# Gathers of a graph aggregation written out with constant addresses, their row numbers read from the sorted list

### What is the reference?

```python
x = x + _L0_gnn_ref(xn, ...) + _L0_mix_ref(xn[None], ...)[0]
x = x + _L0_ffn_ref(...)[0]
x = x + _L1_gnn_ref(xn, src, dst, ...) + _L1_mix_ref(xn[None], ...)[0]
x = x + _L1_ffn_ref(...)[0]

def _L0_gnn_ref(h, W, b, a_src, a_dst, row, col):
    hW = h @ W + b
    s = hW @ a_src.T
    d = hW @ a_dst.T
    for head in range(HEADS):
        e = leaky_relu(s[row, head] + d[col, head], 0.2)
        m = segment_max(e, row, num_segments=N)
        ex = exp(e - m[row])
        den = segment_sum(ex, row, num_segments=N)
        alpha = ex / den[row]
        outs.append(segment_sum(alpha[:, None] * hW[col], row, num_segments=N))
```

### Which lines change?

GpSimd's loop over turns is written out for all 208 steps. Its gathers read their row numbers from the sorted list at a constant address, and wait for the buffer alone. The ring `st_idx`, ScalarE's copies into it and their semaphore are gone.

```diff
-        st_idx = sb("st_idx", [P, STEP_RING, KT], I32)
...
         @block.gpsimd
         def _(pool):
-            def gather(turn, r, first):
-                j = turn * STEP_RING + r
-                pool.wait_ge(idx_staged, j + 1)
-                if not first:
+            for j in range(STEPS):
+                if j >= STEP_RING:
                     pool.wait_ge(scaled, j - (STEP_RING - 1))
                 pool.nop(nofuse=True)
                 for k in range(KT):
-                    pool.indirect_dma_start(got[:, r, k, :], None, table,
-                                            bass.IndirectOffsetOnAxis(ap=st_idx[:, r, k:k + 1], axis=0))\
-                        .then_inc(gathered[r], 16)
-            for r in range(STEP_RING):
-                gather(0, r, True)
-            with pool.Fori(1, TURNS) as turn:
-                for r in range(STEP_RING):
-                    gather(turn, r, False)
+                    pool.indirect_dma_start(got[:, j % STEP_RING, k, :], None, table,
+                                            bass.IndirectOffsetOnAxis(ap=g.col_idx[:, j * KT + k:j * KT + k + 1], axis=0))\
+                        .then_inc(gathered[j % STEP_RING], 16)
...
         @block.scalar
         def _(act):
-            def stage_idx(turn, r):
-                nc.scalar.copy(st_idx[:, r, :], g.col_idx[:, ds((turn * STEP_RING + r) * KT, KT)]).then_inc(idx_staged, 1)
-
...
             def one_turn(turn, first, last):
                 for r in range(STEP_RING):
-                    if not last:
-                        stage_idx(turn + 1, r)
...
-            for r in range(STEP_RING):
-                stage_idx(0, r)
             weigh(0, 0, True)
             all_turns(act, one_turn)
```

More of the change, by code:

```diff
@@ L518, in stage_aggregate @@
         high, peak = (ps_s[:, BEHIND + P + k * KT * 4:BEHIND + P + (k + 1) * KT * 4].rearrange("p (k c) -> p k c", c=4) for k in range(2))
-        idx_staged, hot_ready, hot_t_ready = sem("idx_staged"), sem("hot_ready"), sem("hot_t_ready")
+        hot_ready, hot_t_ready = sem("hot_ready"), sem("hot_t_ready")
         spread_in = [sem(f"spread_in{r}") for r in range(SPREAD_RING)]
```

### What did one profiled run look like?

The page is one execution under the profiler, slowest core; times in us unless marked ns, Lnnn a source line. Parts: engine busy times, 40 slices in busy tenths (PEclk is TensorE's granted clock), DMA queues, the critical chain, the costliest instruction groups (busy, mean ns, idle before and its releaser), DMA issues. The chain is left out here.

```text
span 9104.0 us, 101550 instructions
## 1 busy us (share of the span) xinstructions
PE 5381.1 (59%) x21422; PEld 3790.7 (42%) x21423; DVE 4449.3 (49%) x9058; ACT 1747.3 (19%) x4668; POOL 3466.5 (38%) x3762
## 2 busy tenths in 40 slices
PE   1165555555555555429865555555565555599999
PEld 1154444344434443316533333333344434366666
DVE  8945555555545554632354444444444444553333
ACT  4122212121212221302230000000111111153332
POOL 0035445454554455142234444444554545420000
PEclk7577777777777777559976666666666666699999
DMA  5021111111111111132253333333333333310000
GB/s 98 3 67 39 39 37 39 37 39 37 39 36 38 37 40 36 37 118 65 82 151 86 86 86 85 84 86 87 103 101 96 98 96 96 100 37 7 7 7 28
DMA packets 422675, 566.51 MB, mean 62 GB/s; under 512 B 136167, under 2 KB 278658, under 8 KB 422454
## 3 DMA queue, kind: packets, MB, share of 16 engines
q0 software_dynamic: 143392, 306.68, 13.8%
q1 hardware_dynamic: 279190, 258.75, 10.4%
HBM read 487.52 MB, written 77.61 MB: 62 GB/s over the span
## 5 line engine op out<-in xcount | busy, mean ns | idle before, releaser
L563 POOL DMA_INDIRECT got<-table,st_idx x3328 | 3167.5, 952 | 3206.2 <-DVE weighted L701 1260.0
L635 PE MATMUL ps_sum<-weighted,hot 128*128 128x260 f32 x6656 | 2319.6, 508 | 2484.3 <-DVE acc L709 1747.9
L635 PEld LDWEIGHTS ps_sum<-weighted,hot 128*128 128x128 f32 x6656 | 1611.4, 255 | 3067.0 <-DVE acc L709 1775.1
L709 DVE TENSOR_TENSOR acc<-acc,ps_sum 128x260 f32 x1664 | 707.1, 425 | 3186.5 <-DMA y_rows<-y_e,home_e 1265.4
L701 DVE TENSOR_TENSOR weighted<-got,ps_weight 128x2048 f32<-128x2048 f32 x416 | 949.0, 2281 | 24.6 <-issue 20.3
L594 ACT ACTIVATE ps_weight<-z 128x32 f32<-128x32 f32 x416 | 83.6, 201 | 4199.4 <-DVE z L689 3099.7
L622 PE MATMUL ps_score<-score_split,hot_t 128*128 x3328 | 241.6, 188 | 458.2 <-DVE z L689 229.9
L660 DVE TENSOR_TENSOR hot<-ps_score,row_loc 128x1024 f32<-128x1024 f32 x416 | 506.8, 1218 | 7.5 <-issue 0.2
L3068 DVE SCALAR_TENSOR_TENSOR x_res<-ps_yf,comb,x_res 128x256 f32 x392 | 189.7, 484 | 638.9 <-PE ps_yf L2976 638.9
L622 PEld LDWEIGHTS ps_score<-score_split,hot_t 128*128 128x128 bf16 x3328 | 197.8, 105 | 682.1 <-issue 661.9
L2956 PE MATMUL ps_hf<-acc,ws_f 128*128 (+2 forms) x896 | 348.4, 542 | 6.0 <-ACTq L3003 6.0
(11 more groups left out here) (496 smaller groups left out, 7108.4 us busy)
## 6 DMA issues: line engine op xcount, KB each, us to landing
spread<-row_list SPq DMA_DIRECT2D x416, 256.0 KB
got<-table,st_idx POOLq DMA_INDIRECT x3328
xin_e<-slots_in SPq DMA_DIRECT2D x108, 128.5 KB
slots_in<-nought SPq DMA_DIRECT2D x1, 13824.0 KB
gate_xin<-ball_rows SPq DMA_DIRECT2D x99, 128.0 KB
got_y_e<-y_rows SPq DMA_DIRECT2D x10, 896.0 KB
table<-row_e SPq DMA_DIRECT2D x50, 130.0 KB
ball_rows<-xt SPq DMA_DIRECT2D x10, 640.0 KB
```

Of the source, the lines that this page charges most:

```text
L563: pool.indirect_dma_start(got[:, r, k, :], None, table, bass.IndirectOffsetOnAxis(ap=st_idx[:, r, k:k + 1], axis=0))\
L635: last = nc.tensor.matmul(ps_g[:, p % 2, 0:AW], hot[:, r % 2, k, :], weighted[:, r % 2, k, :], start=(k == 2 * p), stop=(k == 2 * p + 1))
L709: nc.vector.tensor_tensor(acc[:, ds(b * AW, AW)], acc[:, ds(b * AW, AW)], ps_g[:, p % 2, 0:AW], ALU.add).then_inc(added, 1)
```

### How long did it take before?

| what | us |
| --- | --- |
| median of 3 runs (lowest, highest) | 9040.47 (9039.12, 9062.6) |
| profiled execution, its own time | 9105.86 |
| span of the profiled execution | 9104.0 |
| first aggregation, 565 to 3712 us: PE, DVE, ACT, POOL busy | 1701.96, 1673.53, 614.79, 1586.76 |
| second aggregation, 4690 to 7923 us: PE, DVE, ACT, POOL busy | 1755.00, 1428.44, 300.72, 1569.62 |

### What was expected?

No engine was taken as full: a loop of GpSimd's gathers and VectorE's multiply and accumulation bounds the aggregations. Savings of about 100 us (second) and 40 us (first) gave 9040 - 140 = 8900 us, range 8650 to 9130 us.

### Did it help?

Slower: a run takes 2.8% more time than it did.

The changed kernel took 9307.52 us (median, 9298.39 to 9320.75) against 9050.81 us of the kernel before on the same chip: a ratio of 1.0278, with a 95% interval of 1.026 to 1.0296. It is slower by 2.8%. The profiled execution has a span of 9308.5 us, 204.5 us over the one before. The profiled execution of the kernel before was 55 us longer than the median of its runs, so the two profiles show 52 us less of the loss than the medians (256.7 us).

The account below looks back on a forecast made before the run.

Parts of the forecast that it names:

- the effect on the first aggregation: First aggregation, GpSimd's 75 waits for ScalarE's copies: removing them saves 40 us, since late gathers also let VectorE through sooner.
- The loop that the prediction described: Both aggregations: VectorE's multiply releases the next gathers, its accumulation waits behind them; a pair of steps has about 20 us of gathers.
- One reading in it: Second aggregation, L709: VectorE's next accumulation starts only some 2 us after the last gather (6052.28 to 6054.09).
- The sum for the second aggregation: Second aggregation: about 1.6 us of copy delay at each of 65 waits goes away, about 100 us saved.
- The gathers kept their length: GpSimd's gathers in the aggregations: each keeps its 0.95 us after the change.
- the written-out code: GpSimd's written-out gathers: their code should be fetched ahead; no time was given for it.
- The prediction's own rival: Accumulations at L709: longer gather bursts add 20 waits of about 9 us, 9220 us; slower by over 0.3% had chance 0.23.

### Why was the prediction wrong?

**The step that failed** is the effect on the first aggregation. The prediction took it as 40 us faster, reckoning that a late gather there also let VectorE slip through sooner and so gave back part of the gain. It became 301 us slower (3147 to 3448 us). The term was worked out from one step of the second aggregation, in which the copy cost 1.6 us, and the lateness was taken as GpSimd's loss. The wait for ScalarE's copies had been pacing GpSimd: its starts from idle in the first aggregation came 4.2 us after the multiply that freed the buffer, and 0.8 us without the wait. With the copies and that wait put back alone, and the gathers still written out with constant addresses, the kernel took 9034.7 us, 0.9983 of the time before.

**The main cause of the measured outcome** is that without this wait the gathers of two steps join into one burst of 16, and behind the second multiply VectorE stands still until the burst has drained (101 of 104 times in the changed kernel's first aggregation). In the first aggregation 40 bursts of 16 gathers became 99; a multiply during which a gather started was followed by 15.0 us of standing instead of 7.9, in 104 steps instead of 130. That is 1564 us against 1024. Its other waits shrank, and all its waits before accumulations there together grew by 322 us (1399 to 1722), beside 301 us of length. Before the change, too, a burst of 8 had cost 5.2 us and one of 16 10.3 us; that bursts of 16 cost 15.3 us after it is not explained. The counterproof: with a wait added so that a step's gathers start only after VectorE's first accumulation behind the multiply, most bursts had 8 gathers, the waits before accumulations in the whole kernel fell from 3382 to 2211 us, and the kernel took 8155.07 us, 10% below the kernel before. Whether the shorter bursts or their later place did more was not parted.

**The loop that the prediction described was right in its order**: gathers, multiply, a wait of VectorE before its accumulations while the gathers run. One reading in it was not. The prediction had the next accumulation start some 2 us after the last gather, at 6054.09; but in that pair of steps of the kernel before, whose second multiply ended at 6039.70 and whose last gather at 6052.28, an accumulation had started already in the middle of the burst:

```profile
6046.30 0.43 DVE L709 TENSOR_TENSOR acc<-acc,ps_sum 128x260 f32 x1 [6.60 <-DMA y_rows<-y_e,home_e]
```

So a burst slows VectorE, and does not always hold it to its end. **The sum for the second aggregation was about right**: 100 us saved was forecast. 95 us were measured between the two profiles (3233 to 3138 us), and 59 us against the kernel with copies and wait put back (3216 to 3157 us from first gather to last multiply). Most of its bursts, 88 of 118, had 16 gathers already. **The gathers kept their length**, 0.952 and 0.950 us, and the written-out code cost nothing that can be measured.

**The prediction's own rival was the true one, wrongly priced.** It forecast longer bursts, and gave them 20 more waits of 9 us, 9220 us. In the first aggregation the waits of over 9 us before an accumulation rose from 34 to 100, and they were of 15.5 us on average; the shorter waits there fell from 898 to 170 us in total, which the rival did not count. The range ended at 9130 us, below its own rival's price, so it left that case out.

**What holds VectorE** was not asked in the prediction. I took it for the register reads of the block list: with those reads left out 3084 of 3382 us of waits before the accumulations stayed, and with the list on another partition the time was 9304.86 us. What the runs show is wider. In a stage where GpSimd issued 96 gathers and no engine waited for another, ScalarE took 4.2 us instead of 0.32 for a turn of a loop of one copy, and TensorE one matmul per 2.8 us instead of 0.027, with each copy still 191 ns long. During a long run of gathers these engines start their next instruction late, and VectorE's unseen ones (waits, register work) presumably too; that fits the 281 us saved in the one run that left out its register reads. Through which part of the chip the gathers do this stays open. ScalarE's turns still took about 4 us between 684 and 697 us, when the gathers were over and no DMA packet moved, and the profile has no packet of instruction fetching from 571 to 709 us; so neither the transfers nor such fetches account for it, as far as they are recorded.

The Trainium skill, page "Perfetto Trace Analysis", section "Summary: the profiler window per engine type", says that a record of VectorE or ScalarE leaves out decoding and the time in the queues. The trace agrees: the copy's record is 191 ns with and without gathers, and the delay is seen only as idle time with no releaser. The Trainium skill, page "SBUF — State Buffer", section "SBUF: two separate sides", allows contention on the engines' side only at the ports that VectorE and GpSimd share, where TensorE and ScalarE never wait. By that rule the delay of TensorE (2.8 us) and ScalarE (4.2 us) is no contention for these ports. No run here shows whether it is.

### What carries over to other kernels?

A wait that looks useless because its engine is off the critical path may be pacing a producer; before removing it, ask what the producer will run into when it starts at once. Look at how long the runs of GpSimd's gathers are, not only at their total, and start each run behind the consumer's sensitive stretch: one more wait made the changed kernel 12% faster, and 10% faster than the kernel before the change. When an engine stands idle and the named releaser is an instruction of another stage, or nothing, check whether all engines slow down at once.

### What did the runs show of the hardware?

- During a run of indirect gathers from GpSimd the instructions of ScalarE and TensorE start late. In a run of 96 ScalarE kept its speed for 4.6 us and TensorE for 1.6 us; from about 25 us on TensorE started a matmul per 2.8 us and ScalarE a loop turn per 4.2 us, and full speed came back 15 us after the last gather. VectorE went on some 3 us after the last of 16 gathers (2035.19 to 2038.48).
- The DMA engines are far from full: over the first aggregation they were busy 16% of the time, at 35 GB/s. In the second, with rows of 260 floats instead of 68, the wait behind a multiply during which a gather started was 11.9 us beside 15.0. So more bytes per gather did not make the wait longer here.
- A gather costs GpSimd 0.95 us and a gap of 0.30 us whether its index column lies in a small ring or in the long sorted list.
